# Bias rows added by VectorE, gamma and beta folded into layer 2's weights, in a four-layer graph attention kernel

### What is the reference?

```python
# layer 0 (and layer 3, with its own weights)
feat_proj = feats @ fc_w.T + fc_b
q = feat_proj @ q_w.T + q_b ; k = feat_proj @ k_w.T + k_b
masked = q + k.T + (1.0 - adj) * -1e9
masked = where(masked >= 0, masked, 0.01 * masked)
x = softmax(masked) @ feat_proj + feats
# layer 1
scores = where(adj == 0, -1e18, (x @ Wq + bq) @ (x @ Wk + bk).T / 16)
x = x + (where(adj == 0, 0, softmax(scores)) @ x) @ Wc
x = (x - mean(x)) * rsqrt(var(x) + 1e-5) * gamma + beta
# layer 2, 8 heads of 32
Q, K, V = x @ W_q + b_q, x @ W_k + b_k, x @ W_v + b_v
bias = (x @ w_g[:256])[:, :, None] + (x @ w_g[256:])[:, None, :] + b_g + log(adj + 1e-9)
x = softmax(Q @ K.T / sqrt(32) + bias) @ V + x
```

### Which lines change?

The biases of layers 0 and 3 are now added by VectorE to the projection as it leaves PSUM, so the residual input is x itself. The same step writes the values of layer 2. Layer 1's norm ends in (x - mean) * rstd; gamma scales the rows of W_q, W_k, W_v and the gate, and beta's products with them go into the biases. GpSimd makes x * gamma + beta for layer 2's residual. Bias rows are no longer loaded: TensorE transposes the broadcast columns of one small table, which also holds the identity, and ScalarE copies the result. TensorE begins with ten products of ones; the logit rows are also spread by transposes, and pair 1's first projection is of full width at once. The first turned x is loaded from ScalarE's queue. The step lists, banks and some ring sizes are new; of them only the start of TensorE's is shown.

```diff
+warm:0 sp0:0 p0:0 cst:0 sr0:0 kb0:0 p0:1 cst1:0 pt0:0 sr1:0 kb0:1 pv0:0 comb:0 xt1:0 p0:2 bt2:0 pt0:1 tt1:0 xc1:0
+s1:0 pv0:1 kb0:2 pt1:0 xt1:1 sp3:0 pv1:0 tt1:1 pt0:2 xc1:1 s1:1 pv0:2 p0:3 pt1:1 xt2:0 kb0:3 pv1:1 p0:4 v2:0 kt2:0
+qt2:0 xt1:2 cb2:0 sr2:0 pt0:3 xt2:1 sc:0 pv0:3 tt1:2 xc1:2 qt2:1 v2:1 pt2_2:0 kt2:1 s1:2 pt2_3:0 cb2:1 xt1:3 pt2_1:0
+pt2_0:0 sc:1 tt1:3 pv2:0 pt1:2 xc1:3 ot2:0 pv1:2 s1:3 xt3:0 pt2_3:1 p0:5 p3:0 xt2:2 pt2_2:1 pt1:3 pt2_1:1 kb3:0
...
-            def load_rows(part):
-
-                first, end = ROW_PARTS[part]
-                sp.dma_start(flat(rows[:, first:end]), ins["rows"][:, first * D:end * D].broadcast_to([P, (end - first) * D]))                  .then_inc(s[f"rows{part}_loaded"], 16)
-
+            sp.dma_start(table[:], ins["table"]).then_inc(s["table_loaded"], 16)
...
-            def spread_logit_rows(n):
-                def emit(pair):
-                    pe.wait_ge(s["spread_loaded"], 16)
-                    pe.wait_ge(s["ones_done"], 1)
-                    take_bank(pe, f"sp{n}", pair)
-                    first = 0 if n == 0 else 2 * D
-                    pe.matmul(bank_of(f"sp{n}", pair), ones[:], spread[:, first:first + 2 * D], start=True, stop=True)\
-                      .then_inc(made[f"sp{n}"], 1)
+            def warm_up(pair):
+
+                pe.wait_ge(s["ones_done"], 1)
+                for _ in range(WARM):
+                    last = pe.matmul(bank_of("warm", pair)[:, 0:P], ones[:], ones[:], start=True, stop=True)
+                last.then_inc(drained["warm"], 1)
+
+            def spread_columns(name, first, end):
+
+                def emit(pair):
+                    pe.wait_ge(s["table_loaded"], 16)
+                    take_bank(pe, name, pair)
+                    for i in range(first, end):
+                        for c in range(C):
+                            at_column = (i - first) * D + c * P
+                            last = pe.transpose(bank_of(name, pair)[:, at_column:at_column + P],
+                                                column[:, c, i:i + 1].broadcast_to([P, P]), ident)
+                    last.then_inc(made[name], 1)
...
+            def beta_products2(pair):
+
+                pe.wait_ge(s["table_loaded"], 16)
+                take_bank(pe, "bt2", pair)
+                bank = bank_of("bt2", pair)
+                for i, name in enumerate(("2q", "2k")):
+                    pe.wait_ge(s[f"weight{name}_loaded"], 16)
+                    for m in range(C):
+                        for c in range(C):
+                            first = (i * C + m) * 2
+                            pe.matmul(bank[:, first:first + 2], wide[name][:, c, m * P:(m + 1) * P],
+                                      column[:, c, BETA:BETA + 2], start=(c == 0), stop=(c == C - 1))
+                pe.wait_ge(s["weight2v_loaded"], 16)
+                for c in range(C):
+                    last = pe.matmul(bank[:, BETA_ROW:BETA_ROW + DX], column[:, c, BETA:BETA + 1].broadcast_to([P, P]),
+                                     wide["2v"][:, c, :], start=(c == 0), stop=(c == C - 1))
+                last.then_inc(made["bt2"], 1)
...
             def first_projection0(pair):
 
-                pe.wait_ge(s["weight0_loaded"], 16)
+                parts = ((0, D), (D, DX)) if pair == 0 else ((0, DX),)
+                if pair == 0:
+                    pe.wait_ge(s["weight0_loaded"], 16)
                 moved(pe, xt_loaded, pair)
-                for g in range(G):
-                    take_bank(pe, "p0", pair, g)
-                    for c in range(C):
-                        pe.matmul(bank_of("p0", pair, g)[:, 0:D], at(xt0, pair)[:, c, g, :], wide["0"][:, c, 0:D],
-                                  start=(c == 0), stop=(c == C - 1))
-                pe.wait_ge(drained["sp0"], 1)
-                for g in range(G):
-                    for c in range(C):
-                        last = pe.matmul(bank_of("p0", pair, g)[:, D:DX], at(xt0, pair)[:, c, g, :], wide["0"][:, c, D:DX],
-                                         start=(c == 0), stop=(c == C - 1))
+                for first, end in parts:
+                    if end == DX and pair == 0:
+                        pe.wait_ge(drained["sp0"], 1)
+                    for g in range(G):
+                        if first == 0:
+                            take_bank(pe, "p0", pair, g)
+                        for c in range(C):
+                            last = pe.matmul(bank_of("p0", pair, g)[:, first:end], at(xt0, pair)[:, c, g, :],
+                                             wide["0"][:, c, first:end], start=(c == 0), stop=(c == C - 1))
                 last.then_inc(made["p0"], 1)
...
+            def copy_rows(part):
+                def emit(pair):
+                    first, end = ROW_PARTS[part]
+                    ready(act, made[f"sr{part}"], pair)
+                    act.activation(flat(rows[:, first:end]), bank_of(f"sr{part}", pair)[:, 0:(end - first) * D], ACT.Copy)\
+                       .then_inc(drained[f"sr{part}"], 1)
...
-            def copy_projection(name, dst, buffer, columns_read, last_read):
-                def emit(pair):
-
-                    ready(act, columns_read, pair)
-                    read_out(act, last_read, pair, buffer)
-                    act.activation(at(dst, pair), banks_of(name, pair)[:, :, 0:D], ACT.Copy).then_inc(drained[name], 1)
-                return emit
+            def copy_context1(pair):
+                ready(act, s["row1"], pair)
+                read_out(act, made["pv1"], pair, "xc1")
+                act.activation(at(xc1, pair), banks_of("xc1", pair)[:, :, 0:D], ACT.Copy).then_inc(drained["xc1"], 1)
...
-            def copy_v2(pair):
-                ready(act, s["ac2"], pair)
-                read_out(act, made["pv2"], pair, "v2")
-                for g in range(G):
-                    last = act.activation(at(v2, pair)[:, g, :, 0:HD],
-                                          bank_of("v2", pair, g)[:, 0:D].rearrange("p (h d) -> p h d", h=H), ACT.Copy)
-                last.then_inc(drained["v2"], 1)
...
+            act.dma_start(flat4(at(xt0, 0)), ins["x_turned"][0]).then_inc(xt_loaded[0], 16)
...
-                dve.memset(gate_const2[:, :, 1], 0.0)
-                dve.tensor_copy(gate_const2[:, :, 0], scalars[:, B_G2:B_G2 + 1].broadcast_to([P, G]))
-                dve.tensor_scalar(q_bias2[:], column[:, :, BQ2], HD ** -0.5, None, ALU.mult).then_inc(s["gate2_done"], 1)
+                dve.wait_ge(s["table_loaded"], 16)
+                ready(dve, made["bt2"], pair)
+                dve.wait_ge(drained["sr1"], 1)
+                bank = bank_of("bt2", pair)
+                products = bank[:, 0:4 * C].rearrange("p (i m o) -> p i m o", i=2, m=C)
+                dve.tensor_tensor(q_bias2[:], products[:, 0, :, 0], column[:, :, BQ2], ALU.add)
+                dve.tensor_tensor(k_bias2[:], products[:, 1, :, 0], column[:, :, BK2], ALU.add)
+                dve.tensor_copy(gate_const2[:, :, 1], bank[:, BETA_ROW + D + 1:BETA_ROW + DX].broadcast_to([P, G]))
+                dve.tensor_tensor(gate_const2[:, :, 0], bank[:, BETA_ROW + D:BETA_ROW + D + 1].broadcast_to([P, G]),
+                                  scalars[:, B_G2:B_G2 + 1].broadcast_to([P, G]), ALU.add)
+                dve.tensor_tensor(value_row2[:], bank[:, BETA_ROW:BETA_ROW + D], row(BV2), ALU.add).then_inc(drained["bt2"], 1)
+                dve.wait_ge(drained["bt2"], 1)
+                dve.tensor_scalar(q_bias2[:], q_bias2[:], HD ** -0.5, None, ALU.mult).then_inc(s["gate2_done"], 1)
...
+            def biased_projection(name, dst, buffer, added, row_done, columns_read, last_read):
+                def emit(pair):
+
+                    if pair == 0:
+                        dve.wait_ge(row_done, 1)
+                    ready(dve, columns_read, pair)
+                    ready(dve, made[name], pair)
+                    read_out(dve, last_read, pair, buffer)
+                    dve.tensor_tensor(at(dst, pair), banks_of(name, pair)[:, :, 0:D],
+                                      added.rearrange("p (o d) -> p o d", o=1).broadcast_to([P, G, D]), ALU.add)\
+                       .then_inc(drained[name], 1)
...
-                    ready(dve, xb_done, pair)
                     if n == 0:
+                        moved(dve, x_loaded, pair)
                         for reader in last_reads:
                             read_out(dve, reader, pair, "x1")
-                    elif pair >= RINGS["y"]:
-                        dve.wait_ge(y_stored[pair % RINGS["y"]], 16 * (pair // RINGS["y"]))
+                    else:
+                        ready(dve, s["x3_ready"], pair)
+                        if pair >= RINGS["y"]:
+                            dve.wait_ge(y_stored[pair % RINGS["y"]], 16 * (pair // RINGS["y"]))
...
-                                                        scalar=at(rinv[n], pair)[:, g:g + 1], in1=at(xb[n], pair)[:, g, :],
```

(120 more changed lines are left out.)

178 lines of the change are left out of this document (85 added, 93 removed), and 68 rows, old and new, of tables (BANKS, PRODUCTS, RINGS).

### What does the profiler show before the change?

How to read it: one execution, slowest core, us unless ns; L and a number is a source line. 1 busy time by engine, 2 the same in 40 slices (tenths; PEclk the granted TensorE clock), 3 DMA queues, 4 the chain that set the end, 5 groups by cost and what they waited for, 6 DMA issues and landing times. The chain is left out here.

```text
span 215.0 us, 5646 instructions; the slowest of 8 cores (211.9 to 215.0 us)
## 1 busy us (share of the span) xinstructions
PE 193.0 (90%) x1744; PEld 171.2 (80%) x1744; DVE 152.6 (71%) x621; ACT 157.2 (73%) x550; POOL 74.7 (35%) x74
## 2 busy tenths in 40 slices
PE   2999998979989999899999999998999879797863
PEld 0788895969879899599987989997999768685741
DVE  0324539976898786989749996998579975665661
ACT  2015448647789999987899975777869999999360
POOL 0004557896625043205418510855113200220031
PEclk9999699999999999999999999999999999999995
DMA  3798800511060000052000301000010000010012
GB/s 112 183 243 273 165 19 2 124 52 49 3 122 2 3 2 5 2 108 66 2 3 2 101 0 43 11 3 0 0 52 2 5 0 3 2 49 4 0 49 98
DMA packets 10462, 10.52 MB, mean 49 GB/s; under 512 B 833, under 2 KB 9281, under 8 KB 10434
## 3 DMA queue, kind: packets, MB, share of 16 engines
q1 hardware_dynamic: 10434, 10.18, 18.4%
HBM read 8.08 MB, written 2.10 MB: 47 GB/s over the span
## 5 line engine op out<-in xcount | busy, mean ns | idle before, releaser
L737 ACT ACTIVATE te_sb<-te_sb,nmax 128x128 f32<-128x128 f32 x128 | 49.7, 396 | 1.9 <-DVE nmax L1025 1.9
L1025 DVE CUSTOM_DVE_ANT_0 te_sb<-ps,pair_bias_sb 128x128 f32<-128x128 f32 x128 | 28.7, 285 | 4.3 <-PE ps L555 4.0
L737 ACT ACTIVATION_READ_ACCUMULATOR te_sb<-te_sb,nmax 128x1 f32 x128 | 24.9, 195 | 0.0
L684 ACT ACTIVATE e_sb<-leaky_sb,nmax 128x128 f32<-128x128 f32 x48 | 18.9, 400 | 6.9 <-DVE nmax L914 4.6
L675 ACT ACTIVATE fp_sb<-ps 128x512 f32<-128x512 f32 x16 | 9.5, 591 | 17.0 <-DVE qk_sb L869 17.0
L859 DVE TENSOR_TENSOR xlo<-ps,xhi 128x512 fp32r<-128x512 f32 x24 | 16.4, 685 | 7.2 <-ACT xhi L667 7.2
L531 PE MATMUL ps<-fp_sb,pt_sb 128*128 128x256 f32 x64 | 18.7, 418 | 1.4 <-ACT pt_sb L694 0.9
L1157 POOL TENSOR_TENSOR xb_sb<-x,rows 128x512 f32<-128x512 f32 x8 | 10.4, 1304 | 26.8 <-DVE y L957 20.5
L566 PE MATMUL ps<-ident,te_sb 128*128 128x128 f32 x128 | 18.1, 275 | 1.4 <-ACT ptm_sb L717 0.9
L717 ACT ACTIVATE ptm_sb<-ps 128x512 f32<-128x512 f32 x32 | 17.9, 597 | 1.0 <-PE ps L566 0.7
L1152 POOL TENSOR_TENSOR x2b<-x,rows 128x512 f32<-128x512 f32 x8 | 10.4, 1303 | 21.4 <-DVE x L1065 19.7
(11 more groups left out here) (131 smaller groups left out, 574.5 us busy)
## 6 DMA issues: line engine op xcount, KB each, us to landing
xt<-in_x_turned SPq DMA_DIRECT2D x8, 256.0 KB, 4.8
x<-in_x SPq DMA_DIRECT2D x8, 256.0 KB, 5.4
out<-y SPq DMA_DIRECT2D x8, 256.0 KB, 2.5
adj<-in_adj SPq DMA_DIRECT2D x8, 128.0 KB, 3.6
rows<-in_rows SPq DMA_DIRECT2D x1, 512.0 KB, 10.1
w_2v<-in_W_v_and_gate SPq DMA_DIRECT2D x1, 258.0 KB, 9.6
w<-in_fc_w_t SPq DMA_DIRECT2D x1, 256.0 KB, 3.4
te_sb<-in_Wq_t SPq DMA_DIRECT2D x1, 256.0 KB, 7.5
```

Source lines behind the costliest of these rows:

```text
L684: last = act.activation(at(e[n], pair)[:, g, :], at(lk[n], pair)[:, g, :], ACT.Exp, bias=at(nmax[n], pair)[:, g:g + 1], accum_out=at(rsum[ ...
L737: last = act.activation(at(te2, pair)[:, j, c, g, :], at(te2, pair)[:, j, c, g, :], ACT.Exp, scale=-1.0, bias=at(nmax2, pair)[:, j, c, g:g ...
L1025: last = dve.tensor_tensor_reduce(at(te2, pair)[:, j, c, g, :], bank_of(f"sc{j}", pair)[:, (c * G + g) * P:(c * G + g + 1) * P], at(pair_b ...
```

### What were the times without the change?

| | |
|---|---|
| time, median of 3 runs | 218.76 us (218.63 to 218.9) |
| the profiled execution: time, span of its slowest core | 216.86 us, 215.0 us |
| TensorE products busy | 193.0 us (90%), 1744 instructions |
| VectorE / ScalarE / GpSimd busy | 152.6 / 157.2 / 74.7 us |
| TensorE busy in 0 to 10 / 10 to 20 / 20 to 30 us | 5.89 / 9.68 / 9.98 us |
| granted clock in 0 to 20 / 20 to 30 / 30 to 200 us | 1.00 / 0.83 / 1.00 |
| pair 0's first projection, eight fp32 products of 256 columns | from 8.69 us, the next product at 12.24 us: 0.44 us each |
| TensorE busy in 120 to 140 us (of 20) | 19.94 us |
| DMA's busy share, 0 to 10 / 10 to 20 / 20 to 30 us | 0.59 / 0.91 / 0.57 |
| spreading the rows by DMA | 512 KB and 128 KB, 10.1 and 7.3 us to landing |

### What was expected?

TensorE was taken to bound the opening and middle, ScalarE the end. The sum was 218.8 - 2 (opening) - 2 (tail) - 1.5 (middle) = 213.3 us, range 209.5 to 217.8.

### Faster or slower?

The edit saved 2.9% of the run time.

The kernel now takes 212.08 us (median of 4 runs, 211.36 to 213.08) beside 218.69 us for the kernel before (4 runs): a ratio of 0.9714, 95% interval 0.9649 to 0.9778. The profiled execution took 213.08 us, and its slowest core spans 211.2 us. The median of the eight cores' spans in the two traces went from 213.2 to 208.4 us, 4.8 us; the times, which go by the slowest core and by all runs, differ by 6.6 us.

A forecast was written before the change was run, and what follows sets the result against it.

The forecast's parts named there:

- fewer waits for ScalarE are worth 1.5 us: Middle of the kernel: TensorE is nearly full already, so waiting less for ScalarE gains only 1.5 us.
- TensorE waits for nothing, so what counts is its own work: Opening: after its first load TensorE never waits, so its work sets the time; 2 us expected from this stage.
- spared products: Opening: spread product 2.07 us to about 0.5, pair 1's two-column products 0.98 us gone, second spread product perhaps 1 us.
- Its additions: Opening: eighteen extra products and transposes of about 0.12 us, two wide ones of about 0.44; some 3 us, partly filling waits.
- 3.0 us leave the chain; I count 2 us of it: ScalarE-bound tail: about four fp copies and one v copy, 3.0 us, leave ScalarE's chain; 2 us counted as gain.
- VectorE's load: Whole kernel: VectorE takes 16.4 us of additions, loses the 10.5 us norm row, ends at most 5.9 us busier.
- The slower outcome: Opening and middle: TensorE meets beta products before layer-2 weights land and waits for VectorE's queue; 221 us, slower 0.11.
- The other half: Middle, second part of the slower case: TensorE waits for VectorE's longer queue; 221 us with the late weights.

### Why was the prediction right, and where its steps were wrong?

The forecast was 213.3 us, and the kernel took 212.1. The sum came out by luck, because its misses cancel. It expected 2 us in the opening, 1.5 in the middle and 2 near the end. The traces show 2.6, 3.8 and a loss of 1.6 us, as medians of the eight cores. Together that is 4.8 us, while the times, which go by the slowest core and by all runs, differ by 6.6 us.

- **Main cause: VectorE's shorter layer norm.** In the kernel before, TensorE transposes the normalised rows behind two VectorE pieces per graph, 18.0 us in all. They became one, 7.0 us in all. This change alone, made in the kernel before with its lists otherwise untouched and gamma and beta left out, took 215.0 us, 0.983 of before (interval 0.977 to 0.989), which is 3.7 of the 6.3 us that the whole change wins by ratio. From the first pair's norm to the last pair's it won 2.9 of the 3.8 us. TensorE's idle time between 40 and 160 us fell from 5.4 to 2.7 us, and to 1.9 with the whole change. Undoing it in the new kernel cost 11.6 us: TensorE then waits for the norm up to 3.8 us at a time, and the granted clock falls between 41 and 49 us on every core, which has a share in the 11.6 that was not separated. The prediction saw the shorter norm only as room for the copies. Its step "fewer waits for ScalarE are worth 1.5 us" named the wrong engine: with the copies put back on ScalarE in the new kernel, the last pair's norm started only 0.4 us later.
- **Opening: size about right, reason wrong.** The step "TensorE waits for nothing, so what counts is its own work" counted spared products at the pace of the old trace and took that pace as given. It was half speed: instructions of 256 columns took 0.44 us each, at a granted clock of 1.00. Behind ten products of ones pair 0's eight, with eight of two columns, take 2.6 us together. Without those products of ones the new kernel took 215.66 us, and pair 0's norm started at 39.7 us, just as before the change. So all 2.6 us hang on them; they also go with fewer falls of the clock in the opening (on two cores of eight, without them on seven, before the change on all). The rest of the new opening won nothing on balance. Its additions were priced at some 3 us. The products with beta alone took 2.7 us: the prediction set 0.12 us for each product of two columns, and an fp32 product is two instructions of that length. With ten transposes at 0.15 us (four took 0.60) the additions come to an estimated 4.2 us. The Trainium skill ("TensorE: Matmul & The Clock Gate", "Part 1: The HAM clock gate") says that the array starts at 1.2 GHz and gets 2.4 GHz only after it has been busy; the two openings agree, 0.44 and some 0.22 us for 256 columns.
- **Near the end: missed.** "3.0 us leave the chain; I count 2 us of it" did not come. From the last pair's norm to its layer-2 output 2.8 us did leave ScalarE (busy 24.8 us on a core at full clock, 27.6 before), close to the 3.0 counted, but the stretch stayed 28.1 us long. The step that failed is that work taken from ScalarE there turns into time; what bounds the stretch in its place was not tested. Putting the copies back on ScalarE in the new kernel cost 3.0 us, 4.3 at that output, so with its lists the relief seems to be needed, though the place of the copies in ScalarE's list may have a share. Added to the old lists beside the short norm, with the last copies placed so that VectorE does not wait ahead of them, it cost 4.6 us: the way from the first pair's norm to the last pair's went back from 127.6 to 130.7 us, and the short norm's gain there was gone. So in the old lists, as far as was tried, the relief does not pay; how much of the 6.6 us lists and relief bring together beyond norm and opening was not separated.
- **And the clock took some back.** In the kernel after, by the medians, it takes 16.3 us from the last layer-2 output to the end, 14.9 before. The three cores whose granted clock stayed at 1.00 from 180 to 200 us need 14.9, 14.2 and 14.1 us, the five where it fell 15.8 to 16.4. On the slowest core it is 0.88 from 180 to 200 us (before: 1.00); the two cores that kept 1.00 from the start up to 200 us ended at 206.4 and 205.5 us, the slowest at 211.2. Without the products of ones the stretch takes 14.6 us. The runs show the two together, not what makes the clock fall.
- **VectorE's load: the bound held, one term was not seen.** At most 5.9 us more were forecast, 1.3 came. The copies cost 687 and 685 ns each, as priced from an instruction of the same size at 685 ns, and the one-piece norm has a mean of 479 ns, where 510 were allowed; these two make 5.5 us. The other 4.2 us came back from VectorE instructions that got shorter without a change of their own, such as layer 1's flags (3.5 to 1.3 us in all). The flags' long ones all lay beside GpSimd instructions, and GpSimd has 9.3 us less to do.
- **The slower outcome** (TensorE meeting the beta products before their weights are there) did not happen: the slowest core reached them at 21.0 us, and no core waited. The other half, waiting in the middle for VectorE's longer list, is what the old lists did with the copies on VectorE (3.1 us lost from the first pair's norm to the last pair's, beside the short norm alone) and the new lists with the norm back in two pieces (8.6 us). The norm's 11 us kept the change clear of it.

### What carries over to other kernels?

In a pipeline with fixed lists, ask of every piece of work not only which engine has room, but what stands right behind it on the fullest engine; taking 11 us of norm work from VectorE won 3.6 us by itself, and moving 12 us of copies from ScalarE to VectorE on top of that lost 4.6 us. Moving a step to an engine with room can lose more than it wins if the step waits for a buffer in an in-order list. And hold the rows of an opening against later rows of the same shape, on several cores: those taken at the start may be at half pace, and a change can move the moment at which the pace rises.

### What did the runs show of the hardware?

- The granted clock of the profile does not hold the slow start. Before the change TensorE went at half pace at a granted clock of 1.00, 0.43 us for an fp32 instruction of 256 columns where later rows of the same shape have 0.22: on three of eight cores until about 18 us, on the other five until 12 to 14 us. It was busy nearly all of the time from 4.1 us on, in good part with products of two columns, so here being busy did not bring the full pace by itself. The late cores started the first layer norm 2 us later.
- Products of ones are no sure gain. In the old opening they were followed by a granted clock of 0.50 (1.2 of 2.4 GHz) from 10 to 25 us on the slowest core, after TensorE had been busy from 1 us on. Three other cores stayed at half pace through ten products of ones and the whole first projection (0.43 us for an instruction at a granted clock of 1.00). The time did not change (ratio 1.002). In the new kernel all eight cores had full pace at the first projection, six kept 1.00 in the opening, and five lost it between 180 and 200 us.
- On the slowest core of the kernel before, the norm's second piece had a median of 482 ns but a mean of 696, up to 1507 ns. Over the eight cores 34 of its 128 instructions took over 1.25 times the median, and all 34 overlapped a GpSimd instruction on SBUF; of the other 94, 16 did. The same goes for layer 2's residual sum: 1.7 us once per core, beside a GpSimd subtraction, and never above 0.70 us after. Small instructions are hit hardest for their size: layer 1's flags, two columns, have 160 ns in the kernel after and took up to 1102 ns before, and all 32 long ones of 64 overlapped a GpSimd instruction. The Trainium skill ("SBUF — State Buffer", "SBUF: two separate sides") says that a VectorE instruction with two SBUF inputs and a GpSimd instruction exclude each other at a shared port pair, so one waits for the other's end. The trace agrees: the norm's long ones lie beside GpSimd instructions, most of 1.3 to 1.5 us.
